# A selective-scan layer on one core: the sync engine's list of transfers in another order

### What is the reference?

```python
x = hidden_states                                  # (2, 1024, 512)
xn = layernorm(x)
xi, z = split(xn @ in_proj_w)                      # 1024 channels each
xc = silu(causal_conv(xi, conv_w) + conv_b)
dt_r, Bm, Cm = rmsnorm of the parts 32, 16, 16 of (xc @ x_proj_w.T)
dt = softplus(dt_r @ dt_proj_w.T + dt_bias)
for t in positions:                                # 16 states a channel
    h = exp(dt[t] * A) * h + dt[t] * B[t] * xc[t]
    ys[t] = sum over the states of h * C[t]
s = ((ys + D * xc) * silu(z)) @ out_proj_w.T
g = silu(down(silu(gate(xn)) * up(xn)))            # 512 -> 1376 -> 512
out = x + s * g
```

### What does the change do?

The entries of the two lists are put in another order; the lists hold the same entries as before, and the last part, `SP_END`, stays as it is. Nothing else changes: no wait, no transfer and no other engine's instructions.

```diff
-SP_ORDER = [[("z", 0, 0), ("z", 0, 1), ("G", 2), ("G", 3), ("G", 4), ("B", 2), ("Z", 1), ("B", 3), ("G", 5), ("B", 4),
-             ("G", 6), ("z", 1, 0), ("B", 5), ("z", 1, 1), ("Z", 2), ("B", 6), ("G", 7), ("B", 7), ("z", 2, 0), ("B", 8),
-             ("G", 8), ("z", 2, 1), ("B", 9), ("Z", 3), ("B", 10), ("G", 9), ("z", 3, 0), ("B", 11), ("G", 10),
+SP_ORDER = [[("z", 0, 0), ("z", 0, 1), ("G", 2), ("G", 3), ("B", 2), ("G", 4), ("B", 3), ("Z", 1), ("B", 4), ("G", 5),
+             ("B", 5), ("z", 1, 0), ("G", 6), ("z", 1, 1), ("B", 6), ("Z", 2), ("B", 7), ("G", 7), ("B", 8), ("z", 2, 0),
+             ("G", 8), ("z", 2, 1), ("B", 9), ("Z", 3), ("B", 10), ("G", 9), ("B", 11), ("z", 3, 0), ("G", 10),
              ("z", 3, 1), ("B", 12)] + SP_END,
-            [("G", 2), ("G", 3), ("Z", 0), ("B", 2), ("G", 4), ("B", 3), ("z", 0, 0), ("G", 5), ("B", 4), ("z", 0, 1),
-             ("Z", 1), ("B", 5), ("G", 6), ("B", 6), ("z", 1, 0), ("G", 7), ("B", 7), ("z", 1, 1), ("Z", 2), ("B", 8),
-             ("G", 8), ("B", 9), ("z", 2, 0), ("B", 10), ("Z", 3), ("z", 2, 1), ("B", 11), ("G", 9), ("z", 3, 0),
+            [("G", 2), ("G", 3), ("B", 2), ("Z", 0), ("B", 3), ("G", 4), ("B", 4), ("z", 0, 0), ("G", 5), ("z", 0, 1),
+             ("B", 5), ("Z", 1), ("B", 6), ("G", 6), ("B", 7), ("z", 1, 0), ("G", 7), ("z", 1, 1), ("B", 8), ("Z", 2),
+             ("B", 9), ("G", 8), ("B", 10), ("z", 2, 0), ("Z", 3), ("z", 2, 1), ("B", 11), ("G", 9), ("z", 3, 0),
              ("B", 12), ("G", 10), ("z", 3, 1)] + SP_END]
```

### What does the profiler show before the change?

One profiled execution on the slowest core, in us unless ns is written; L12 is line 12 of the kernel. 1 busy time (PEld: TensorE's weight loads), 2 busy tenths in 40 slices (PEclk: granted clock), 3 DMA queues, 4 the chain that ended last, 5 costly groups with the idle time before them and its releaser, 6 DMA issues.

```text
span 1134.7 us, 12277 instructions
## 1 busy us (share of the span) xinstructions
PE 1092.9 (96%) x4302; PEld 582.4 (51%) x4302; DVE 931.3 (82%) x741; ACT 672.4 (59%) x850; POOL 734.3 (65%) x406
## 2 busy tenths in 40 slices
PE   5999999999999999999999999999999999989998
PEld 3444455555445565554443345555554555556543
DVE  3897899999999999996324469999999999989720
ACT  3224577787657787774023357778776578867410
POOL 3000779999658899980410039899995689999211
PEclk9999999999999999999999999999999999999999
DMA  7664479999945999999511134999996299998950
GB/s 239 224 210 143 134 172 225 236 245 209 215 161 140 235 244 242 224 199 310 189 37 38 37 120 108 243 243 239 216 220 213 90 211 255 238 238 190 277 186 37
DMA packets 62450, 216.49 MB, mean 191 GB/s; under 512 B 6794, under 2 KB 6922, under 8 KB 61876
## 3 DMA queue, kind: packets, MB, share of 16 engines
q0 software_dynamic: 16128, 88.09, 39.0%
q1 hardware_dynamic: 44676, 121.93, 32.1%
q10 hardware_dynamic: 1584, 5.68, 1.2%
HBM read 104.61 MB, written 22.98 MB: 112 GB/s over the span
## 4 chain that ended last, share of the span: by engine, by line
POOL 34%; PE 29%; issue 21%; DVE 9%; DMA 4%; ACT 2%; POOLq 0%; SPq 0%; DVEq 0%
POOL ub L647 23%; POOL yT L657 11%; PE psM L1124 8%; PE psM L1064 8%; PE psA L875 4%; DVE hb L1301 3%; PE psT L1039 3%; DMA w_ts<-w_gu_scratch 2%; PE psM L907 2%; DVE hid L1151 1%; DMA yT<-yc 1%; PE psA L1009 1%; DVE xc L1292 1%; DVE xc L1272 1%; PE psT L870 1%
## 5 line engine op out<-in xcount | busy, mean ns | idle before, releaser
L647 POOL TENSOR_TENSOR ub<-dtx,bn 128x1024 f32<-128x1024 f32 x256 | 673.1, 3224 | 249.2 <-DMA bn<-ss_rows_scratch 204.8
L1301 DVE TENSOR_TENSOR_SCAN hb<-psA,ub 128x1024 f32<-128x1024 f32 x256 | 578.9, 2279 | 27.2 <-POOL ub L647 21.7
L761 ACT ACTIVATE psA<-dt,cc 128x1024 f32<-128x1024 f32 x256 | 286.0, 1119 | 129.0 <-DVE hb L1301 127.7
L907 PE MATMUL psM<-xnT,w_ts 128*126 128x512 f32 x704 | 330.5, 598 | 7.3 <-DMA w_ts<-w_gu_scratch 5.3
L1039 PEld LDWEIGHTS psT<-ident,hb 128*128 128x128 f32 x1920 | 220.8, 141 | 157.6 <-issue 77.0
L1039 PE MATMUL psT<-ident,hb 128*128 128x128 f32 x1920 | 259.7, 275 | 12.0 <-DVE yT L1151 5.5
L785 ACT ACTIVATE yc<-psT,ssm 128x512 f32<-128x512 f32 x336 | 216.9, 679 | 41.0 <-PE psT L1039 29.0
L657 POOL DMA_DIRECT2D yT<-yc x112 | 186.9, 1669 | 19.3 <-DMA yT<-yc 14.9
L907 PEld LDWEIGHTS psM<-xnT,w_ts 128*126 128x126 f32 x704 | 121.7, 189 | 115.7 <-issue 108.2
L1064 PE MATMUL psM<-w_dn,hid 126*128 126x512 f32 x352 | 163.3, 594 | 0.0
L875 PE MATMUL psA<-xnT,w_ts 128*128 128x512 f32 x256 | 114.9, 600 | 0.0
(11 more groups left out here) (86 smaller groups left out, 590.8 us busy)
## 6 DMA issues: line engine op xcount, KB each, us to landing
yT<-yc POOLq DMA_DIRECT2D x112, 768.0 KB, 9.3
bn<-ss_rows_scratch SPq DMA_DIRECT2D x68, 512.0 KB, 6.2
w_ts<-w_gu_scratch SPq DMA_DIRECT2D x44, 504.0 KB, 4.9
w_ts<-w_in_dram SPq DMA_DIRECT2D x32, 256.0 KB, 4.2
z_scratch<-hid SPq DMA_DIRECT2D x32, 256.0 KB, 6.6
hb<-z_scratch SPq DMA_DIRECT2D x16, 512.0 KB, 7.7
w_gu_scratch<-hid ACTq DMA_DIRECT2D x11, 504.0 KB, 5.2
yT<-x_dram SPq DMA_DIRECT2D x8, 512.0 KB, 8.7
```

Source lines behind the costliest of these rows:

```text
L647: pool.tensor_tensor(ub[:, u % UB, :], dtx[:, i, :], bn[:, t, :], ALU.mult).then_inc(s_u, 1)
L761: act.activation(psA[:, i % 2, :], dt[:, i, :], ACT.Exp, scale=negA[:, h * DH + i, bass.ds(n, 1)]).then_inc(s_a, 1)
L907: mm = pe.matmul(psM[0:IM, gu, :], w_ts[:, t, at:at + IM], xnT[:, k, h * CH:(h + 1) * CH], start=(k == 0), stop=(k == HK - 1))
L1301: dve.tensor_tensor_scan(hb[:, t * DH + i, :], psA[:, i % 2, :], ub[:, unit(b, h, n, i) % UB, :], 0.0, ALU.mult, ALU.add).then_inc(s_scan, 1)
```

### What were the times without the change?

| | us |
|---|---|
| median of 3 runs | 1135.1 |
| lowest and highest | 1132.51, 1139.34 |
| the profiled execution, its own time | 1136.54 |
| the profiled execution, its span | 1134.7 |
| busy: TensorE matmul | 1092.9 (96%) |
| busy: vector engine | 931.3 (82%) |
| busy: GpSimd | 734.3 (65%) |
| busy: ScalarE | 672.4 (59%) |

### What happened to the run time?

Run time went down by 1.4%.

The kernel with the new lists takes 1119.66 us (median of 6 runs, 1117.95 to 1123.7); the kernel before, in 6 runs beside them, takes 1137.55 us. The ratio is 0.9862, with a 95% interval of 0.9834 to 0.9890: about 16 us (0.0138 x 1137.55) faster; the interval is 12.5 to 18.9 us, and the medians lie 17.9 us apart. The two profiled executions differ by less, 1134.7 - 1121.1 = 13.6 us of span. 1127 us had been predicted; the time lies inside the range, 0.7 us above its lower end.

The account below looks back on a forecast made before the run. GpSimd, the vector engine and TensorE, nearly equally loaded, were taken to bound the scan stages, which follow whichever is held up; 2 x (2.8 + 1.2) = 8 us saved, 1135 - 8 = 1127 us, range 1119 to 1136.

Parts of the forecast that it names:

- a late row holds GpSimd up: Scan stages: row 4 of B, sent late behind a tile, idled GpSimd 4.72 us in the first, 2.92 in the second.
- the cause is the place in the list: Sync engine's strictly ordered list: row 4 stood behind a tile; moved ahead, it leaves up to 6.5 us sooner.
- the price of a wait: Scan stages: only what the vector engine and TensorE can use of GpSimd's wait counts; 2.8 us first stage, 1.2 second.
- took it to repeat the first: Second image: repeats both scan stages with the same lists, so 2 x (2.8 + 1.2) = 8 us.
- row 4 was the wait to count on: Scan stages: gain drawn from row 4's waits, 4.72 and 2.92 us; rows 2, 3 and most others also moved.
- an earlier row might only queue longer: Later in a stage, where the DMA share is 0.98, an earlier row only queues longer; part of the gain lost.
- a row not yet free might hold a weight tile back, to 1150 us: Four stages: TensorE waits for the tile, its clock falls, 2 + 1.7 us each, nothing gained; slower had chance 0.08.
- part might be lost again later in a stage: Scan stages: part of the 8 us gain can be lost later, where the DMA engines show a share of 0.98.

### Why the prediction had the cause and too small a sum

What made the kernel faster is that GpSimd no longer waits in the scan stages for rows of B that the sync engine sent for late. Seven such waits in the scan stages, 17.7 us together, are gone, the span of the profiled execution fell by 13.6 us, and the time by 1.4% (ratio 0.9862, interval 0.9834 to 0.9890), about 16 us. The prediction gave 8 us, half of it. That the time still fell inside its range of 1119 to 1136 us, 0.7 us above the lower end, is owed to the width of the range.

**That a late row holds GpSimd up, and that the cause is the place in the list, was right.** Row 4 left at 149.01 instead of 156.03 us, as soon as its slot was free, and the wait of 4.72 us went. Against the start of the stage it left 6.5 us sooner, as forecast. In both lists the tile that it had stood behind was tile 5; in the second stage it was not another one. With all of the change but row 4, which was put back behind its tile, the kernel took as long as before (ratio 1.0010, interval 0.9989 to 1.0031). The Trainium skill says, in "DMA: Bandwidth & Descriptors", section "Anatomy of one DMA — SWDGE (gpsimd) path", which follows a transfer issued by GpSimd, that the DMA engines do not wait on semaphores and that any such wait happens on the issuing sequencer before dispatch. The trace agrees for the transfers that the sync engine issues: before, row 4 left 0.36 us after the tile ahead of it (155.67 and 156.03), although its own slot had been free since 149.53.

**The step that failed is the price of a wait.** The prediction said that what counts is not GpSimd's idle time but what the vector engine and TensorE can use of it, took their idle time in the one stretch with the wait, and put 2.8 us on each first stage and 1.2 us on each second one; how the 2.8 follows from 2.35 us, 2.03 us and 1.7 us for a lower clock it did not say. The first stages gained 4.97 and 3.38 us, the second 1.04 and 3.12. Across eight orders of the list, a first stage without a late row from row 4 on took 191.9 us on average, and each microsecond of waiting, at row 4, 5 or 8, added 0.9 us. When row 8 alone was made late in the middle of the new order, waits of 4.62 and 5.04 us lengthened the stages by 4.0 and 4.4 us, though the vector engine had been busy there all of the time.

The second image shows the step plainest. The prediction took it to repeat the first, but its wait at row 4 was 3.31 us, and in the stretch with it and the next the vector engine was idle for only 0.89 and 0.40 us and the granted clock was 1.00, as these stretches of the kernel before read (span; busy time of PE, PEld, DVE, ACT, POOL; granted clock; DMA share; GB/s):

```profile
710.00:721.00 11.00, 10.42 (x47) 5.71 (x46) 10.11 (x7) 8.44 (x12) 7.61 (x6) 1.00 1.00 249
721.00:742.00 21.00, 20.45 (x91) 11.83 (x92) 20.60 (x14) 16.20 (x22) 21.00 (x13) 1.00 0.97 225
```

Still the stage became 3.38 us shorter when this wait, and one of 0.93 us at row 2, were gone. So the price is neither the idle time beside the wait nor a lower clock, both of which the prediction had weighed: over the six stages with a late row in which the granted clock stayed at 1.00, 21.6 us of waits cost 19.5 us.

The idle time had been counted over too short a stretch. In the first image the vector engine lost 2.35 us in the 11 us with the wait, but went on losing in the next 63 us; these are stretches of the kernel before (same columns):

```profile
193.00:214.00 21.00, 20.59 (x95) 12.21 (x94) 20.60 (x15) 17.08 (x23) 21.00 (x13) 1.00 1.02 261
214.00:235.00 21.00, 19.74 (x92) 11.50 (x90) 20.07 (x15) 15.84 (x21) 19.85 (x12) 1.00 0.97 226
```

With the 0.54 us of the stretch from 172 to 193 us the vector engine's idle time is 2.35 + 0.54 + 0.40 + 0.93 = 4.22 us. The timeline puts nearly all of it down to GpSimd's products (start, duration, engine, line, operation [idle before <-releaser]):

```profile
168.98 2.29 DVE L1301 TENSOR_TENSOR_SCAN hb<-psA,ub 128x1024 f32<-128x1024 f32 x1 [2.35 <-POOL ub L647]
174.51 2.29 DVE L1301 TENSOR_TENSOR_SCAN hb<-psA,ub 128x1024 f32<-128x1024 f32 x1 [0.40 <-POOL ub L647]
...
207.79 2.29 DVE L1301 TENSOR_TENSOR_SCAN hb<-psA,ub 128x1024 f32<-128x1024 f32 x1 [0.40 <-POOL ub L647]
...
220.07 2.29 DVE L1301 TENSOR_TENSOR_SCAN hb<-psA,ub 128x1024 f32<-128x1024 f32 x1 [0.93 <-POOL ub L647]
```

In the kernel after it is none from 160.5 to 234.5 us; the stretches there that answer to the two above read (columns of the stretches):

```profile
192.50:213.50 21.00, 20.95 (x97) 12.47 (x96) 21.00 (x15) 17.66 (x24) 21.00 (x13) 1.00 1.02 249
213.50:234.50 21.00, 20.58 (x94) 11.73 (x93) 21.00 (x15) 16.76 (x23) 20.49 (x13) 1.00 0.96 227
```

GpSimd shows the same from its side: in both kernels it needs the same time from row 4 to its last pair of products in the stage (166.54 to 293.57 is 127.0 us, 161.23 to 287.80 is 126.6), so it caught up on nothing behind the wait.

**That row 4 was the wait to count on hid a second late row.** The sum was drawn from row 4's waits in the trace before. With row 4 alone moved ahead the kernel gained 0.4% (0.9960), since GpSimd, 5 us earlier, then waited 3.96 and 4.84 us for row 5. With rows 4 to 7 moved and the rest left as it was it gained 1.1% (0.9891, interval 0.9846 to 0.9936). A row ahead of time counted only if the next was in time too. The prediction had named the other rows as moved and given them no part in the sum; without their move the kernel would have gained 0.4%, less than the forecast.

**That an earlier row might only queue longer did not come true.** The DMA share in the stretch from 160.5 us reached 1.03, and yet GpSimd started on row 4 and on row 5 without a wait. **That a row not yet free might hold a weight tile back, to 1150 us, did not either**: tile 5 left 35.86 us after the stage's first product in both kernels (155.67 - 119.81, 155.12 - 119.26), and over the execution TensorE waited 5.4 us for gate/up tiles, in four waits, where it had waited 5.3 us in three.

**That part might be lost again later in a stage was right in one stage.** In the second stage of the first image row 4 began 3.2 us earlier within the stage (after 52.48 instead of 55.68 us), and the stage ended only 1.04 us earlier. This stretch of the kernel after lies between (columns of the stretches):

```profile
425.50:446.50 21.00, 19.08 (x84) 11.71 (x83) 18.31 (x12) 14.75 (x20) 20.68 (x11) 0.92 1.04 259
```

The vector engine idled 2.69 us there and the mean granted clock was 0.92. TensorE waited 1.9 us for a gate/up tile within it; before, it had waited 0.85 us for the same tile. What sets the length of the second stages is not settled: in the profiles they took 224.0 to 228.6 us in the first image and 266.3 to 273.1 in the second. Taken alone, the new first list gave 6.4 us and the new second list 9.0 us, and the product of the two ratios, 0.9865, is that of the whole change; within the noise each list brought its share by itself. The second list's interval, 6.5 to 11.5 us, holds the 7.79 us of the three waits that its old order had there (1.83 us at row 2, 2.92 and 3.04 at row 4), while the two profiled second stages gained 4.16 us; which of the two is nearer stays open.

The Trainium skill's "Perfetto Trace Analysis", section "Identifying the Most-Contended Engine", advises to optimise first the engine with the highest occupancy, and not to judge TensorE by its matmul busy time. Of the vector engine, ScalarE and GpSimd that was the vector engine, at 82% of the span. The 1.4% here came from the waits of GpSimd, busy 65% of it; within the scan stages both were near their limit, each busy for all 21.00 us from 171.5 to 192.5 us of the kernel after.

### What carries over to other kernels?

Where one engine issues many transfers in order, set each free slot's time in the trace against the time at which its transfer left: a gap between the two that ends with another entry's wait is a matter of order, and mending it takes no other instruction. In a stage in which several engines are near their limit, price a wait of a few microseconds near its full length and not by the others' idle time beside it: here nine tenths of it in the first stages, while the second stages gave back 4.16 us for 7.79. Before counting on one late transfer, ask whether the next one would be in time for an engine that runs earlier by that much: here one row ahead gave 0.4%, four gave 1.1%.

### What did the runs show of the hardware?

TensorE's granted clock fell after some pauses of a few microseconds and not after others. In the kernel before, TensorE was idle for 2.03 us before 171.97 us, and the mean granted clock was 0.92 from 172 to 193 us. With row 4 alone moved, it was idle for 2.55 us before 731.17 us, and the clock was 1.00 from 732 to 753 us; what made the difference is not shown. With row 8 late, after a wait of 3.28 us for a weight tile the six matmuls from 1009.66 us took 5.48 us, where four had taken 1.88 us shortly before the wait; the mean granted clock was 0.70 from 1007 to 1018.5 us, so for part of that stretch the lower of the two levels was granted, and GpSimd was idle for 4.78 of its 11.5 us. Over ten executions of that kernel the time went with the mean granted clock, 1127.29 us at 0.998 and 1137.99 us at 0.990. In the kernel after, the DMA engines showed a share of 0.95 to 1.04 in most stretches of 21 us of the scan stages, and every row of B within the stages still landed in time.
